# Queries and keys from operands in two parts, with the rows split into an idle buffer

**Profiler page.** How to read it: one execution, slowest core, us unless ns; L and a number is a source line. 1 busy time by engine, 2 the same in 40 slices (tenths; PEclk the granted TensorE clock), 3 DMA queues, 4 the chain that set the end, 5 groups by cost and what they waited for, 6 DMA issues and landing times. The chain is left out here.

```text
span 4626.1 us, 77021 instructions
## 1 busy us (share of the span) xinstructions
PE 4301.7 (93%) x27200; PEld 2689.2 (58%) x27200; DVE 3322.3 (72%) x6508; ACT 2417.2 (52%) x5160; POOL 1298.9 (28%) x1367
## 2 busy tenths in 40 slices
PE   4899999999999999999999999999998789999998
PEld 2355555555555555555555555555554468888887
DVE  5576777677777767677767777667777858887875
ACT  1555555555555555555555555555555434444433
POOL 1122222222222222222222222222221234344343
PEclk7899999999999999999999999999998889999998
DMA  4222222222222222222222222222110112122221
GB/s 134 86 66 65 65 65 70 68 70 68 70 66 65 65 65 66 71 74 65 65 65 70 72 70 72 70 65 65 61 44 15 36 38 80 65 65 80 65 69 60
DMA packets 192670, 307.41 MB, mean 66 GB/s; under 512 B 40420, under 2 KB 80292, under 8 KB 192294
## 3 DMA queue, kind: packets, MB, share of 16 engines
q1 hardware_dynamic: 190358, 301.95, 20.4%
q10 hardware_dynamic: 1936, 0.53, 0.1%
HBM read 182.52 MB, written 117.71 MB: 65 GB/s over the span
## 5 line engine op out<-in xcount | busy, mean ns | idle before, releaser
L837 DVE TENSOR_REDUCE nmax<-PS 128x2 f32<-128x1024 f32 x1024 | 1247.1, 1220 | 370.5 <-PE PS L1103 369.0
L722 ACT ACTIVATE probs<-PS 128x1024 f32<-128x1024 f32 x1024 | 1047.8, 1023 | 638.3 <-PE PS L1088 637.5
L676 POOL TENSOR_TENSOR pl_own<-pl_own,recl 128x768 f32<-128x768 f32 x192 | 282.7, 1472 | 1042.5 <-DVE recl L901 1042.5
L947 PE MATMUL PS<-probs,vx 128*17 128x512 f32 x4096 | 552.1, 611 | 0.0
L1088 PE MATMUL PS<-qs,ks 50*128 50x512 f32 x2048 | 517.3, 500 | 33.8 <-ACT probs L722 29.4
L1103 PE MATMUL PS<-ks,qs 48*128 48x512 f32 x2048 | 449.0, 433 | 78.9 <-DVE nmax L837 58.0
L1088 PEld LDWEIGHTS PS<-qs,ks 50*128 50x128 f32 x2048 | 195.9, 184 | 363.4 <-issue 277.3
L708 ACT ACTIVATE pl_own<-PS,nml 128x256 f32<-128x256 f32 (+1 forms) x768 | 337.4, 451 | 132.6 <-DVE nml L848 69.2
L1103 PEld LDWEIGHTS PS<-ks,qs 48*128 48x128 f32 x2048 | 199.3, 190 | 162.4 <-DVE nmax L837 108.4
L1303 ACT ACTIVATE ph<-PS,nmh 128x257 f32<-128x257 f32 x256 | 118.2, 475 | 322.4 <-DVE nmh L1335 322.4
L636 POOL TENSOR_TENSOR xn<-xn,b_o 128x1024 f32<-128x1024 f32 x32 | 75.5, 2359 | 620.9 <-DMA xn<-in_x_dram 620.9
(11 more groups left out here) (240 smaller groups left out, 9067.0 us busy)
## 6 DMA issues: line engine op xcount, KB each, us to landing
parts_d<-parts SPq DMA_DIRECT2D x256, 256.0 KB, 2.0
qs<-parts_d SPq DMA_DIRECT2D x768, 64.0 KB, 2.2
ks<-parts_d SPq DMA_DIRECT2D x768, 64.0 KB, 2.2
xT_s<-in_xT_dram SPq DMA_DIRECT2D x32, 512.0 KB, 3.8
xn<-in_x_dram SPq DMA_DIRECT2D x32, 512.0 KB, 4.0
norm_d<-xn SPq DMA_DIRECT2D x32, 512.0 KB, 2.6
light_d<-x SPq DMA_DIRECT2D x32, 512.0 KB, 3.4
probs<-norm_d SPq DMA_DIRECT2D x32, 512.0 KB, 4.8
```

What stands on the lines that cost most here:

```text
L676: nc.gpsimd.tensor_tensor(wide, wide, recl[:, h, 0:3].rearrange("p (j a) -> p j a", a=1) .broadcast_to([P, 3, 2 * P]), ALU.mult).then_inc( ...
L722: nc.scalar.activation(probs[:, 2 * (n % 3):2 * (n % 3) + 2, :], PS[:, 2:4, :], ACT.Exp).then_inc(s_p, 1)
L837: nc.vector.reduce_max(top[:, u // 2 % 4, u % 2, :], PS[:, into:into + 2, :], AX.X, negate=True).then_inc(s_max, 1)
L947: ins = nc.tensor.matmul(PS[32 * r:32 * r + W1, PV_BANK, :], vx[par][:, t, 4 * hg + r, :], probs[:, 2 * ((32 * curs + 2 * m + r // 2) % 3) ...
```

**Timings so far.**

| | before |
|---|---|
| median of 3 runs | 4621.1 us (4616.47 to 4627.93) |
| profiled execution: its time, its span | 4627.82 us, 4626.1 us |
| TensorE busy | 4301.7 us, 93% |
| VectorE busy | 3322.3 us, 72% |
| ScalarE busy | 2417.2 us, 52% |
| GpSimd busy | 1298.9 us, 28% |
| mean granted TensorE clock | 0.972 |
| L722, ScalarE, one 128x1024 activation from PSUM | 1023 ns in the mean |
| L907, VectorE, one 128x512 subtraction (LO part of the local rows) | 0.68 us |

**Computes.**

```python
def attn(x):                       # 16 heads of 16
    Q, K, V = (x @ W.T + b + 2 * (x @ A.T @ B.T) for W, b, A, B in qkv)
    energy = einsum('nqhd,nkhd->nhqk', Q, K) / sqrt(16)
    out = einsum('nhqk,nkhd->nqhd', softmax(energy), V)
    return lora_linear(out, Wo, bo, Ao, Bo)
x = layernorm(x + attn(x))
light = local_attn(ln(x))          # 8 heads of 64, windows of 64 and their neighbours
sq, iq = route(x, rt_q, 128); skv, ikv = route(x, rt_kv, 256)   # 50 iterations, then top-k
heavy = heavy_attn(x[iq], x[ikv], skv) * sq
out = null_q, with heavy set at rows iq
x = layernorm(x + out + light)
```

**Change tried.** The weights of queries and keys are kept in two parts (HI and LO, type float32r), split once before the first loop. At the opening of each round ScalarE copies the transposed rows of the sequence as float32r into xlT, the buffer of the local rows, which lies idle until the steps 14 and 15 of the round; VectorE subtracts that copy from the rows to form the low part. Each of the tiles "qk 0" to "qk 3" then is six float32r products instead of two float32 ones. The split results of the projections go into the first half of the buffer of the local values instead of a buffer of their own, with waits so that neither use overtakes the other. The scratch of the routing and the heavy query weights move to other buffers: the weights are loaded at the end of the first loop into the values' buffer, and the second loop waits for them. Hunks that only rename scratch or move a wait of the routing are left out.

```diff
@@ -176,7 +176,7 @@
 
-        w_q = sb("w_q", [P, C, E]); w_k = sb("w_k", [P, C, E])
+        wqk = sb("wqk", [P, 2, 2, C, E], F32R)
         w_v = sb("w_v", [P, C, E]); w_o = sb("w_o", [P, C, E])
@@ -196,6 +195,7 @@
 
+        s_rhi = step_sem("s_rhi"); s_rlo = step_sem("s_rlo")
         s_xT = step_sem("s_xT"); s_x = step_sem("s_x"); s_xb = step_sem("s_xb")
@@ -232,13 +232,11 @@
         probs = sb("probs", [P, 6, S])
-        parts = sb("parts", [P, 2, S], F32R)
         s_r, low, junk_r, score = xT_s[0][0:R, 0, :], xT_s[0][0:R, 1, :], xT_s[1][0:R, 0, :], xT_s[1][0:R, 1, :]
         one = junk_r
-        key, gt, eq = (w[0:R, :, :].rearrange("p c e -> p (c e)") for w in (w_q, w_k, w_v))
         vx_flat = [vx[n][:, :, :, :].rearrange("p t h d -> p (t h d)") for n in range(2)]
-        work = tuple(vx_flat[0][0:R, n * S:(n + 1) * S] for n in range(2))
-        mask, slot, cum, inv, chosen = work[0], work[0], work[1], eq, gt
+        works = [tuple(vx_flat[0][0:R, n * S:(n + 1) * S] for n in range(2))]
+        key, cum, eq, inv = s_r, s_r, low, low
         na1 = sb("na1", [R, 1]); kk = sb("kk", [R, 1]); invk = sb("invk", [R, 1]); na = sb("na", [R, 1]); ref = sb("ref", [R, 1])
@@ -253,7 +251,7 @@
         who, nsplit = split_view(qs[1], 0, (4, M2)), split_view(qs[1], 4, (4, T))
-        whq = parts[:, :, :].bitcast(F32)
+        whq = vx_flat[0][:, 0:C * IN2].rearrange("p (c e) -> p c e", c=C)
         w_in = [plain_view(probs, 0, 2, C), plain_view(probs, 2, 2, C), plain_view(probs, 4, 2, M2)]
@@ -393,6 +393,9 @@
             lora_a, lora_b = x1[0:RANK, :, :], xn[0:RANK, :, :]
+            w_q, w_k = (qkl[:, n, :].rearrange("p (c e) -> p c e", c=C) for n in range(2))
+            weights = [(w_q, wq, aq, vec_q), (w_k, wk, ak, vec_k), (w_v, wv, av, vec_v), (w_o, wo, ao, vec_o)]
+            parts = vl[:, 0:2, :].bitcast(F32R)
 
@@ -426,6 +429,9 @@
                     act.wait_ge(s_small, 16 * 9)
+                    for n, w in enumerate((w_q, w_k)):
+                        act.wait_ge(s_lora_used, n + 1)
+                        nc.scalar.activation(wqk[:, n, HI, :, :], w, ACT.Copy).then_inc(s_whi, 1)
 
@@ -464,6 +470,9 @@
                     dve.wait_ge(s_ready, 1)
+                    for n, w in enumerate((w_q, w_k)):
+                        dve.wait_ge(s_whi, n + 1)
+                        nc.vector.tensor_tensor(wqk[:, n, LO, :, :], w, wqk[:, n, HI, :, :], ALU.subtract).then_inc(s_wlo, 1)
 
@@ -546,7 +555,10 @@
                                 sp.wait_ge(r_slot, 1)
-                                sp.dma_start(slot_d, slot).then_inc(r_end, 16)
+                                sp.dma_start(slot_d, works[0][1]).then_inc(r_end, 16)
+                                sp.wait_ge(r_T, 2 * T)
+                                sp.wait_ge(r_end, 16)
+                                sp.dma_start(whq, h_q.rearrange("(c p) e -> p c e", p=P)).then_inc(h_wq, 16)
                                 sp.wait_ge(h_wlo, 3)
@@ -615,6 +627,8 @@
                                 pool.wait_ge(*taken(f, f"qk {n}"))
+                                if n == 0 and had(f, "prev"):
+                                    pool.wait_ge(c_full, full(f - 1, "O 3"))
                                 chunks = 4 * loads + n
@@ -722,6 +736,12 @@
                                             heads_out(m // 4 - 1)
+                                    if "load" in has and (m, k) == (0, 1):
+                                        if before(f, "xT"):
+                                            act.wait_ge(s_xT, 16 * before(f, "xT"))
+                                        if had(f, "prev"):
+                                            act.wait_ge(c_full, max(full(f - 1, f"lp {n}") for n in range(3 * M2)))
+                                        nc.scalar.activation(xlT[:, HI, :, :], xT_s[par][:, :, :], ACT.Copy).then_inc(s_rhi, 1)
                                     if "prev" in has and k % 2 == 0 and 28 <= 4 * m + k <= 56 and (4 * m + k - 28) % 4 == 0:
@@ -754,6 +774,9 @@
                                         elif kind == "lp":
+                                            if "load" in has:
+                                                for part in range(2):
+                                                    act.wait_ge(s_parts[part], 64 * (loads + 1))
                                             ins = nc.scalar.activation(vl[:, n - 2 * M2, :], b, ACT.Copy)
@@ -824,9 +847,6 @@
                                 dve.wait_ge(s_pv, 16 * curs)
-                            if p == -2:
-                                dve.wait_ge(s_wl, 1)
-                                nc.vector.tensor_tensor(wl[:, LO, :, :], wl_in, wl[:, HI, :, :], ALU.subtract).then_inc(s_wl, 1)
                             for m in range(16):
@@ -881,6 +901,9 @@
                                         elif kind == "lp":
+                                            if "load" in has:
+                                                for part in range(2):
+                                                    dve.wait_ge(s_parts[part], 64 * (loads + 1))
                                             ins = nc.vector.tensor_copy(vl[:, n - 2 * M2, :], b)
@@ -906,6 +929,13 @@
                                                                 ALU.subtract).then_inc(s_xlo, 1)
+                                    if p == -2 and (m, k) == (15, 3):
+                                        dve.wait_ge(s_wl, 1)
+                                        nc.vector.tensor_tensor(wl[:, LO, :, :], wl_in, wl[:, HI, :, :], ALU.subtract).then_inc(s_wl, 1)
+                                    if "load" in has and (m, k) == (0, 3):
+                                        dve.wait_ge(s_rhi, loads + 1)
+                                        nc.vector.tensor_tensor(xlT[:, LO, :, :], xT_s[par][:, :, :], xlT[:, HI, :, :],
+                                                                ALU.subtract).then_inc(s_rlo, 1)
                                     if "prev" in has and (m, k) == (2, 0):
@@ -972,11 +1002,10 @@
                                 elif kind == "qk":
-                                    if before(f, "xT"):
-                                        pe.wait_ge(s_xT, 16 * before(f, "xT"))
+                                    pe.wait_ge(s_rlo, loads + 1)
                                     for c in range(C):
-                                        ins = nc.tensor.matmul(b, (w_q, w_k)[n // C][:, c, (n % C) * P:(n % C + 1) * P],
-                                                               xT_s[par][:, c, :], start=c == 0, stop=c == C - 1)
+                                        ins = product(b, lambda part: wqk[:, n // C, part, c, (n % C) * P:(n % C + 1) * P],
+                                                      lambda part: xlT[:, part, c, :], c == 0, c == C - 1)
                                 elif kind == "v":
@@ -1140,6 +1169,7 @@
             outb = sb3("outb", [P, 2, T, E])
+            works.append([sb3(f"work{n}", [R, S])[:, :] for n in range(2)])
             slotTs.append(sb3("slotT", [P, T, 2 * NB])); scoreTs.append(sb3("scoreT", [P, T, 2 * NB]))
@@ -1196,8 +1226,8 @@
                         for r in range(2):
-                            sp.dma_start(s_r[r * NB + EARLY:(r + 1) * NB, :],
-                                         route_d[EARLY:NB, r * T:(r + 1) * T, :].rearrange("b t s -> b (t s)")).then_inc(r_in, 16)
+                            sp.dma_start(s_r[r * NB:(r + 1) * NB, :],
+                                         route_d[:, r * T:(r + 1) * T, :].rearrange("b t s -> b (t s)")).then_inc(r_in, 16)
                         for f, (p, par, has) in enumerate(phases):
@@ -1430,6 +1460,7 @@
                         pe.wait_ge(h_ones, 4)
+                        pe.wait_ge(h_wq, 16)
                         for f, (p, par, has) in enumerate(phases):
...
```

More of the change, by code:

```diff
@@ L185, in block_kernel @@
         half = sb("half", [P, 4 * T])
-        weights = [(w_q, wq, aq, vec_q), (w_k, wk, ak, vec_k), (w_v, wv, av, vec_v), (w_o, wo, ao, vec_o)]
         s_w = sem("s_w"); s_init = sem("s_init"); s_ident = sem("s_ident")
-        s_lora = sem("s_lora"); s_lora_used = sem("s_lora_used"); s_ready = sem("s_ready"); s_wl = sem("s_wl"); s_wl_in = sem("s_wl_in"); s_small = sem("s_small"); s_x0 = sem("s_x0"); s_mask = sem("s_mask")
+        s_lora = sem("s_lora"); s_lora_used = sem("s_lora_used"); s_ready = sem("s_ready"); s_wl = sem("s_wl"); s_wl_in = sem("s_wl_in"); s_small = sem("s_small"); s_whi = sem("s_whi"); s_wlo = sem("s_wlo"); s_x0 = sem("s_x0"); s_mask = sem("s_mask")
         step_sems = []
@@ L264, in block_kernel @@
         iota_c = sb("iota_c", [P, 1])
-        h_w = sem("h_w"); h_whi = sem("h_whi"); h_wlo = sem("h_wlo")
+        h_w = sem("h_w"); h_whi = sem("h_whi"); h_wlo = sem("h_wlo"); h_wq = sem("h_wq")
         h_norm = [sem("h_norm0"), sem("h_norm1")]
@@ L274, in route_turn @@
             b, t = divmod(j, SPAN + 1)
+            work = works[g]
```

(15 more changed lines are left out.)

**Predicted.** TensorE was taken to bound a round's first eleven steps, busy VectorE the stretch behind. Keeping 0.4 to 0.5 us a round gave 14 us, less some 3 us once: 11 to 12 us off, 4609 us, range 4588 to 4627.

**After the run.** Change in run time: -0.92%.

| | before | after |
|---|---|---|
| median | 4623.17 us of 4 runs (4616.47 to 4627.93) | 4579.89 us of 4 runs (4578.69 to 4582.01) |
| ratio, 95% interval | | 0.9908 (0.9891 to 0.9925), faster |
| profiled execution: its time, its span | 4627.82 us, 4626.1 us | 4578.69 us, 4576.6 us |
| TensorE busy | 4301.7 us | 4242.8 us |
| VectorE busy | 3322.3 us | 3320.2 us |

VectorE got 32 subtractions of 1.22 us more, 39 us, and is still no busier, since its multiply-and-reduce operations became 35 us shorter in all.

What follows compares the result with a forecast made beforehand.

Steps and rivals of the forecast that it cites:

- TensorE sets the pace of the first steps, and a tile in two parts saves 0.34 us: First eleven steps of a round: TensorE never idles; each query or key tile falls from 1.82 to about 1.48 us.
- The row split makes TensorE wait 0.8 us and eats what the query tiles save: Round opening: VectorE's subtraction splits the rows at about 2079.4 us, TensorE is ready at 2078.59; this eats 0.68 us.
- the product ahead of the layer norm starts 0.1 us late: Behind the first two tiles of a round: the layer norm, which hangs on this product, begins 0.1 us late.
- The key tiles close VectorE's gap of 0.54 us ahead of the values: Last two tiles of a round: they give TensorE 0.68 us; VectorE's idle gap before the first values (L876) closes.
- 0.4 to 0.5 us a round is kept: Whole round: of the tiles' savings only this much stays, 14 us over the kernel.
- What lies behind is a busy VectorE whose time stays as it is: From 2096 to 2106 us: VectorE sets the pace, busy 9.92 of 10 us, while TensorE idles 2.2 us.
- The strongest way to the slower side: Split wait delays the maximum; stage from 2096 us collides worse with GpSimd's splits: 0.6 us lost a round, 4640 us; slower 0.13.
- Once-only costs of some 3 us: Outside the rounds: splitting the weights, the first rows and the later load of the heavy query weights, some 3 us once.

**Why the prediction was wrong: VectorE's busy time held waits for GpSimd.**

The main cause: in the kernel before, VectorE's multiply-and-reduce of 128x256 (L927) ran into the subtractions with which GpSimd splits queries and keys, and then took 1.5 us instead of 0.41. VectorE held up TensorE in just that stretch, from the transposes of the layer norm to the first local projection. The changed kernel has its first values 0.62 us earlier in a round, VectorE so finishes the third of these operations before GpSimd starts to subtract, and the stretch fell from 7.17 to 6.11 us (medians). In three of 25 rounds of the kernel before the subtraction happened to start late; there the stretch took 6.26 us. The kernel before, with nothing changed but GpSimd's splits held back until these operations are over, took 4566.97 us against 4621.61, with all float32 products in place; its rounds lost as much as those of the changed kernel (3388.1 and 3389.0 us for 31 of them, 3444.4 before). The changed kernel with 0.69 us of thrown away products behind the layer norm's product, which puts the values back, took 4631.74 us instead of 4579.89: 1.7 us a round for 0.69 us of work.

Step by step:

- **TensorE sets the pace of the first steps, and a tile in two parts saves 0.34 us.** Right: 1.82 us became 1.47. The Trainium skill, FP8 and Floating Point Precision, TensorE Precision Notes, says that a true float32 product takes four passes through the array. The traces agree: a float32 product held TensorE for 1.82 / 2 = 0.91 us, four times the 0.23 us from one float32r product to the next (2055.25 to 2055.48 us). Six times 0.23 would be 1.38 us; the tile took 0.09 us more.
- **The row split makes TensorE wait 0.8 us and eats what the query tiles save; the product ahead of the layer norm starts 0.1 us late.** Right: the wait is 0.73 us, the product starts 0.14 us late (18.40 us into the round instead of 18.26). With the key tiles alone in two parts, which need no wait ahead of that product, it starts at 18.26, and the kernel took 4574.06 us, no longer than with all four (4579.89).
- **The key tiles close VectorE's gap of 0.54 us ahead of the values, and 0.4 to 0.5 us a round is kept.** Right as far as the layer norm's transposes: these start 0.62 - 0.14 = 0.48 us earlier in a round.
- **What lies behind is a busy VectorE whose time stays as it is.** This step failed. It took VectorE's 9.92 busy us of 10 for work that a shift leaves as it is. In that stretch three multiply-and-reduce operations showed 1.53, 1.50 and 1.51 us, the others 0.41 to 0.61; the same instruction on the same shape cannot have 1.1 us more to do. The stretch became 1.06 us shorter in the typical round, twice the 0.4 to 0.5 us that the prediction kept in all.
- **The strongest way to the slower side was that the stretch collides worse with GpSimd.** The mechanism was seen, its direction was not worked out. VectorE started its third operation at 2098.00 us and GpSimd its subtraction at 2097.97, and the forecast itself moved VectorE forward by 0.4 to 0.5 us, enough to turn their order round, since GpSimd's work hangs on the layer norm and not on the values. In the trace of the changed kernel the third operation starts 0.86 us earlier behind the layer norm's product and the subtraction 0.24 us later.
- **The clock was not in the sum.** In the trace before it fell to half six times in the steady rounds, in the very stretch in which TensorE waits for VectorE, which then took up to 10.1 us. After the change it never fell there. The mean of that stretch lay 0.47 us above its median before and 0.04 after, so about 0.4 us a round went with the falls in these two executions. Their number is not fixed by the stretch alone: with the query tiles alone in two parts, and with the thrown away products, the stretch was as long as before and the traces show two and four falls.
- **Once-only costs of some 3 us.** Too low: 4.3 us at the start and 1.6 behind the last round, 5.9 together, in one trace of each kernel.

The measured sum of a round is 0.48 us from the earlier values, 1.06 from the shorter stretch behind them and some 0.4 from the clock, 1.9 in all (111.05 us became 109.14). The forecast had only the first of the three. It came out too high mainly because of the other two, and not because of the arithmetic of the tiles.

On the meeting itself the Trainium skill, SBUF — State Buffer, Who interferes with whom, states that a VectorE instruction with two SBUF inputs contends with a GpSimd instruction that reads SBUF, and (same page, SBUF: two separate sides) that the port pair is "an exclusive lock, not a bandwidth split": who starts first keeps it for the whole instruction, the other waits. The traces agree: VectorE's operation (two inputs in SBUF) began 0.03 us behind a subtraction of 1.28 us and took 1.53 instead of 0.41, and ended at 2099.53, 0.28 us behind the subtraction's end at 2099.25. (Alone it takes 0.41, so 0.13 us of it are not explained by a wait to the very end.) The other way round, a subtraction of GpSimd that began 0.04 us behind a VectorE subtraction of 0.68 us (L907, two inputs in SBUF) took 1.79 us instead of 1.28. The reductions between them (L837), which read PSUM alone, took 1.15 to 1.23 us in all 1024 instances of the kernel before.

What stays open: with the query tiles alone in two parts the kernel took 4601.27 us in the median, 4584 to 4618 by execution, where the account above would have it at about 4630, as its values come no earlier. With GpSimd's subtraction fixed behind VectorE's operation it took 4592.08 us and with VectorE's behind GpSimd's copy 4674.62, so the order counts; how often each order came up in the executions without a trace was not seen. The changed kernel with GpSimd's splits held back as well was not run, so whether the two gains add up is open.

**What to carry to other kernels.**

Before taking an engine's busy share for its work, look at the least and the median duration of one instruction form: where one shape shows 0.41 and 1.5 us, the difference is a wait inside the busy time, and a small shift can give it back or bring it on. Price a shift of a few tenths of a microsecond not by its own size, but by which meetings of VectorE and GpSimd it turns round, and try first to keep GpSimd's work on SBUF out of the stretch in which VectorE is the one waited for: one wait in the kernel before, with no change to the arithmetic, took 55 us off where the whole change took 43. An experiment that fixes the order both ways tells such a race from the arithmetic that seems to explain the time.

**What the runs showed of the hardware.**

- A VectorE operation of 0.41 us with two inputs in SBUF that began behind a GpSimd subtraction of 128x512 float32 ended 0.28 or 0.29 us behind the end of that subtraction in every meeting shown here: it took 1.53 us when it began 0.03 us behind, and 1.15 when it began 0.42 us behind. Behind a GpSimd copy of the same size (0.61 us alone) it took up to 0.83 us.
- GpSimd is held up as well: its copy took 0.82 us instead of 0.61 when it began 0.07 us behind such an operation, and its subtraction 1.79 instead of 1.28 when it began 0.04 us behind a VectorE subtraction of 0.68 us.
- Rounds of one execution differ by this order: with the subtraction 0.03 us ahead, VectorE's third multiply-and-reduce took 1.53 us and the stretch 7.17, with the subtraction 0.72 us behind 0.82 and 6.26. With the queries alone in two parts whole executions spread over 34 us of 4600; that the order is the reason was not shown.
- TensorE's granted clock fell to 1.2 GHz in the steady rounds 6 times in the kernel before, never in the changed one or with the splits held back, 2 times with the keys alone in two parts, and 16 times where VectorE was made to meet GpSimd in each round. In the kernel before each of the six came within the stretch in which TensorE waits most, 0.22, 0.44, 0.81 and 0.69 us for VectorE and ScalarE.
